# Attention on 32 images: the tiles that TensorE reads as rounded operands placed at multiples of 512 bytes

## The edit

The allocation helper asks for a multiple of 512 bytes for each fp32r tile: `at`, `wv`, `xs`, `g`, `v` and `e`. The other tiles keep 32. A row of `wv` is held in 384 elements (1536 bytes) in place of 258 (1032 bytes); the matmuls read the same 258 of it. No instruction is added or taken away.

```diff
     VW = C + 2
+    LINE = 512
+    VROW = C + LINE // 4
...
         def sb(name, shape, dt=F32):
-            return ctx.enter_context(nc.sbuf_tensor(name, shape, dt))
+            return ctx.enter_context(nc.sbuf_tensor(name, shape, dt, align_bytes=LINE if dt is F32R else 32))
...
-        wv = {p: sb(f"wv_{p}", [P, CB, VW], F32R) for p in ("hi", "lo")}
+        wv = {p: sb(f"wv_{p}", [P, CB, VROW], F32R) for p in ("hi", "lo")}
...
                     last = product(ring[t % RING][:, 0:VW],
                                    lambda a, cb: xs[a][:, cb, i * P:(i + 1) * P],
-                                   lambda m_, cb: wv[m_][:, cb, :], CB)
+                                   lambda m_, cb: wv[m_][:, cb, 0:VW], CB)
```

## The computation

```python
skip = x
qkv = jnp.einsum('oc,bchw->bohw', w_in, x) + b_in[None, :, None, None]
q, k, v = jnp.split(qkv, 3, axis=1)
scores = jnp.einsum('bchw,bcHW->bhwHW', q, k).reshape(b, h, w, h * w) / math.sqrt(c)
attn = jax.nn.softmax(scores, axis=-1).reshape(b, h, w, h, w)
h = jnp.einsum('bhwHW,bcHW->bchw', attn, v)
out = jnp.einsum('oc,bchw->bohw', w_out, h) + b_out[None, :, None, None]
return out + skip
```

## Baseline

| what | value |
| --- | --- |
| median of 3 runs | 1814.24 us (1814.12 to 1814.78) |
| the profiled execution, its own time | 1813.84 us |
| the profiled execution, its span | 1812.0 us |
| mean granted TensorE clock | 0.999 |
| PE (TensorE matmul) busy | 1794.6 us (99%) |
| PEld (TensorE weight load) busy | 1493.6 us (82%) |
| POOL (GpSimd) busy | 1442.5 us (80%) |
| DVE (VectorE) busy | 1386.0 us (76%) |
| ACT (ScalarE) busy | 1182.5 us (65%) |

### Profiler output for the unedited kernel

One profiled execution on the slowest core, in us unless ns is written; L12 is line 12 of the kernel. 1 busy time (PEld: TensorE's weight loads), 2 busy tenths in 40 slices (PEclk: granted clock), 3 DMA queues, 4 the chain that ended last, 5 costly groups with the idle time before them and its releaser, 6 DMA issues.

```text
span 1812.0 us, 27846 instructions
## 1 busy us (share of the span) xinstructions
PE 1794.6 (99%) x8496; PEld 1493.6 (82%) x8496; DVE 1386.0 (76%) x2577; ACT 1182.5 (65%) x1793; POOL 1442.5 (80%) x644
## 2 busy tenths in 40 slices
PE   8999999999999999999999999999999999999997
PEld 7788888888888888888888888888888888888886
DVE  4777877778777787777787777877778777778778
ACT  4766666766766766666667676666666666665764
POOL 1887778977779777798777897777987778877777
PEclk9999999999999999999999999999999999999999
DMA  2011110011110111101111101111011110011100
GB/s 70 1 48 47 47 35 33 25 46 46 35 46 12 46 46 46 35 23 35 46 46 35 46 12 46 46 35 46 12 46 46 46 35 28 30 46 46 35 24 35
DMA packets 36961, 68.38 MB, mean 38 GB/s; under 512 B 3152, under 2 KB 4176, under 8 KB 36944
## 3 DMA queue, kind: packets, MB, share of 16 engines
q1 hardware_dynamic: 35888, 68.17, 10.8%
q10 hardware_dynamic: 1056, 0.00, 0.0%
HBM read 34.61 MB, written 33.55 MB: 38 GB/s over the span
## 4 chain that ended last, share of the span: by engine, by line
PE 96%; DVE 2%; POOL 1%; ACT 0%; DMA 0%; issue 0%; DVEq 0%; SPq 0%
PE ring L620 58%; PE pv L666 38%; POOL e_lo L256 1%; DVE e_lo L499 0%; PE ring L675 0%; DVE s L493 0%; DMA win<-in_L_conv_w_in 0%; PE mx L675 0%; ACT e_hi L367 0%; POOL x_lo L250 0%; POOL dsum L263 0%; DVE m L455 0%; DVE den L478 0%; DVE mb L461 0%; ACT g_hi L339 0%
## 5 line engine op out<-in xcount | busy, mean ns | idle before, releaser
L256 POOL TENSOR_TENSOR e_lo<-s,e_hi 128x1024 fp32r<-128x1024 f32 x252 | 599.3, 2411 | 332.2 <-ACT e_hi L367 332.2
L353 ACT ACTIVATE s<-ring,sk 128x512 f32<-128x512 f32 x512 | 352.7, 690 | 269.9 <-PE ring L620 269.8
L360 ACT ACTIVATE s<-s 128x1024 f32<-128x1024 f32 x256 | 271.0, 1059 | 254.7 <-DVE s L493 250.4
L666 PE MATMUL pv<-e_hi,v_lo 128*128 128x512 f32 x1008 | 398.7, 395 | 1.4 <-POOL e_lo L256 1.4
L666 PE MATMUL pv<-e_hi,v_hi 128*128 128x512 f32 x1008 | 398.2, 395 | 0.0
L666 PE MATMUL pv<-e_lo,v_hi 128*128 128x512 f32 x1008 | 398.0, 395 | 0.0
L436 DVE TENSOR_TENSOR mx<-mx,s 128x512 f32<-128x512 f32 x384 | 268.3, 699 | 122.2 <-ACT s L353 116.4
L263 POOL TENSOR_TENSOR dsum<-dsum,s 128x1024 f32<-128x1024 f32 x128 | 310.4, 2425 | 13.9
L620 PE MATMUL ring<-x_hi,g_lo 128*128 128x512 f32 x1024 | 316.2, 390 | 0.0
L620 PE MATMUL ring<-x_lo,g_hi 128*128 128x512 f32 x1024 | 315.7, 390 | 0.0
L620 PE MATMUL ring<-x_hi,g_hi 128*128 128x512 f32 x1024 | 315.5, 389 | 0.0
(11 more groups left out here) (75 smaller groups left out, 2411.8 us busy)
## 6 DMA issues: line engine op xcount, KB each, us to landing
raw<-in_x SPq DMA_DIRECT2D x64, 512.0 KB, 4.5
out<-o SPq DMA_DIRECT2D x64, 512.0 KB, 2.8
win<-in_L_conv_w_in SPq DMA_DIRECT2D x1, 512.0 KB, 5.7
wout<-in_L_conv_w_out SPq DMA_DIRECT2D x1, 256.0 KB, 3.3
win<-in_L_conv_w_in SPq DMA_DIRECT2D x1, 256.0 KB, 7.3
bin<-in_L_conv_b_in ACTq DMA_DIRECT2D x1, 3.0 KB, 3.9
bout<-in_L_conv_b_out ACTq DMA_DIRECT2D x1, 1.0 KB, 5.5
```

The costliest lines, as they stand in the source:

```text
L256: nc.gpsimd.tensor_tensor(e["lo"][:, part, :], s[j][:, part, :], e["hi"][:, part, :].bitcast(F32), ALU.subtract).then_inc(e_lo, 1)
L353: nc.scalar.activation(s[j][:, kt, :], ring[kt % RING][:], ACT.Identity, bias=sk[:, kt:kt + 1]).then_inc(scores_out, 1)
L360: nc.scalar.activation(s[j][:, part, :], s[j][:, part, :], ACT.Exp, scale=SCALE).then_inc(exp_done, 1)
L666: last = nc.tensor.matmul(banks[ob][:], v[par][a][:, kt, ob * P:(ob + 1) * P], e[m_][:, kt, :], start=(kt == 0 and i == 0), stop=(kt == KT ...
```

## Timing with the edit

Run time went down by 1.2%.

The changed kernel takes 1791.97 us (1791.61 to 1792.51, 4 runs) against 1814.18 us (the median of the kernel before with a fourth run added): 22 us less, a ratio of 0.9875 with a 95% interval of 0.9863 to 0.9886.

The account below looks back on a forecast made before the run. The prediction took TensorE to bound the kernel. Removing 5.9 ns from each of 3,840 value and g matmuls, 23 us, was to bring 1814 us to 1791 us, with a range of 1740 to 1817 us.

Parts of the forecast that it names:

- TensorE bounds the kernel: Whole kernel: TensorE's matmuls hold 96% of the chain that ended last, so a gain between matmuls comes through nearly whole.
- The value and g matmuls have 6 ns more than the score matmuls: Value and g stages: 233.3 ns per matmul against 227.5 ns for scores, taken as the cost of where tiles lie.
- 22.7 us was the term: Value and g stages: the change takes 5.9 ns from each of 3,840 matmuls, given as 23 us.
- one tile in an odd place: Value and g stages: one tile, a weight row of 512 bytes or the moving columns, costs time by its own place.
- The places themselves: Tile addresses added up from sizes: x, g and v 256 bytes past a multiple of 512, e 288, at 64.
- The rival that the 6 ns belong to the order of banks or to the pipeline: Value and g stages: placing gains nothing, time stays at 1814 us; chance 0.34 for within 0.2%.
- The 13.5 ns beyond one column per cycle might also shrink: All 8,448 matmuls: if 256 bytes is odd too, part of this fixed time goes, each 3 ns another 25 us.
- That the v matmuls of 258 columns show no extra: v stages: 121.3 ns per matmul without extra although wv rows lie oddest, named as evidence against the theory.
- Slower by contention: All matmuls: TensorE's reads meet other engines' accesses more often, 2 ns each, 17 us, to 1831 us; chance 0.08 for slower.

## Looking back

### Why the prediction was right in the time and wrong in the reason

The main cause of the gain: in the value stages, which read v as weights and move the exponentials e, a 512-column matmul whose weight tile and moving tile lay at different places, counted up to multiples of 256 bytes, took 233 ns on average, and one where they lie alike takes 226.7 ns. The change puts all of them at the same place. With nothing changed in the kernel before but e moved to the place where v already lay (384 bytes past a multiple of 512), the kernel took 1794.2 us and not 1814.4, 20 of the 22 us.

That the time of 1791 us came out is partly luck. The change puts every tile at a round address and beside its partner's place at once, so the wrong reason and the right one give the same time here. They part as soon as one tile is moved alone.

- *TensorE bounds the kernel, so a shorter distance between matmuls comes through nearly whole.* Right. PE's busy time fell by 22.4 us and the kernel by 22.2.
- *The value and g matmuls have 6 ns more than the score matmuls, from where tiles lie.* Right as an observation, and near in size. 22.7 us was the term (3,840 matmuls times 5.9 ns). The value stages gave 19.9 us and the g stages 3.9, together about 23.9. The score stages gave 0.8 more, and the start, the v stages and the last value stage took 3.3 back. The g stages gave less than their count: the second g stage of each image went from 2.81 us only to 2.75 us and not to 2.72, although its tiles lie alike. Why is open.
- *The cost is that of one tile in an odd place, of a weight row or of the moving columns.* This is the step that failed. The runs show a cost of the pair in its place. With all rounded tiles 32 bytes off, the kernel took 1792.3 us, as quick as with all at multiples of 512. With e alone at multiples of 512 and v left at 384, it took 1813.4 us, no faster than before beyond the noise. Moving only v or only e away by 32 or 64 bytes slowed every value stage from 10.88 to 11.2 us. It is a relation between two tiles. The trace of the kernel before allowed both readings. Its score stages read two tiles at one place (384), and its slower stages read one tile from there and one from elsewhere. Whether the other tile paid for its own place, or for not being where its partner is, could not be told from that.
- *The places themselves.* They were added up from a first tile at a multiple of 512, but that tile lies 128 bytes past one: x, g and v lay at 384 and not 256, e at 416 and at at 192. The distances between tiles, on which the forecast rests, are unaffected.
- *The rival that the 6 ns belong to the order of banks or to the pipeline, with 1814 us.* It fell: with e moved to v's place and order and banks as before, a value stage went from 11.20 to 10.88 us.
- *The 13.5 ns beyond one column per cycle might also shrink.* They did not: 512 columns at 2.4 GHz (granted clock 0.999) are 213.3 ns, and 226.7 - 213.3 = 13.4 ns are left with everything at multiples of 512. No stage of 512 columns is below that. The Trainium skill (TensorE: Matmul & The Clock Gate, "⑤ NX overlap") states 215.7 ns as measured from start to start for 512 columns; no stage of this case's fp32r matmuls, each with a weight load of its own, came nearer to it than 226.7 ns.
- *That the v matmuls of 258 columns show no extra spoke against the theory.* The objection was nearly sound as a fact. Where no wait disturbs them they took 119.7 ns with all tiles alike (a stage of 24 in 2.87 us), and 119.9 ns with wv 32 bytes off against x and its rows padded. Before, with rows of 1032 bytes, they took 121.3. So the padding or the rest of the placing saves some 1.6 ns each, about 2.4 us in all. Which of them does it was not isolated.
- *Not foreseen: a new wait.* The v stages grew from 187.4 to 189.1 us, although the matmuls in them came closer together, because TensorE now reaches a PSUM bank before VectorE has emptied it: in the first v stage of an image, 3.00 us against 2.87 in the second. With v moved 32 or 64 bytes away from e, so that the value stages were slow again, these stages summed to 185.1 us. So the wait gives back about 4.0 us.
- *Slower by contention, since all tiles share a place.* It did not come in the score stages, whose tiles were alike before and after: they kept 10.88 to 10.92 us for 48. Whether it is behind the 2.75 us of the second g stage was not tried.

The start, until the first g matmul, was 1.5 us longer in the profile after. The same stretch took 14.4 to 15.7 us in the profiles of the experiments, whatever their placing, so no cause is given for it.

### What to carry to other kernels

Where matmuls of long moving operands run back to back with a weight load each, compare the distance from start to start between stages and list where their tiles lie: two stages of the same shape at different paces are worth a look at the addresses. What paid here, with fp32r tiles and 128x128 weights, is that weights and moving tiles lie alike up to multiples of 256 bytes (the 256 rests on one run). Giving all of them one common alignment is the easy way to that, while aligning one of them alone may gain nothing. Then look for the wait that a quicker engine runs into, by a weight load that starts together with its matmul.

### What the runs showed of the hardware that was not expected

- Two SBUF operands of TensorE interact by their addresses. In the value stages a difference of 32, 64 or 128 bytes between weight tile and moving tile cost the same 6.4 to 6.7 ns per matmul of 512 columns; a difference of 0 or 256 cost nothing. Lying alike does not always give the short distance: in the very first g stage, ahead of the image loop, the distances behind the first average 231 ns in the kernel after, with all tiles alike, and 233 ns in the kernel before. Why is open. The Trainium skill (TensorE: Matmul & The Clock Gate, "④ DRAIN") describes two independent read ports, one for the moving operand and one for the weights; by that alone the two addresses should not meet. Here they do, and the measurement decides. The mechanism behind it was not found.
- A round address by itself is worth nothing here: all tiles at 32 gave 1792.3 us, all at 0 gave 1792.0. The Trainium skill (SBUF — State Buffer, "Specifications (TRN2)") speaks of lines of 16 bytes with a penalty for crossing to a new one. Both places are multiples of 16, and the runs agree as far as the two cost alike.
- Moving one of the four tiles v_hi, v_lo, e_hi and e_lo (v_lo alone, by 32 bytes) cost as much as moving both of v: 11.2 us for 48 matmuls, where a cost per misplaced pair would have given 10.99. Why is open.
- With 258 columns in place of 512, a difference of 32 bytes showed no cost (119.9 ns per matmul against 119.7 with tiles alike). Whether the length is the reason was not tried.
